# Score runs behind both tiles of a pair, and GpSimd's early groups spread over the first pairs

### Which function is being tuned?

```python
t = to_tokens(_gn(x))                       # n = 16384 pixels, 256 channels
k = _ln(proj(t + pos, Wk, bk), gK, bK)      # 8 heads of 32
v = _ln(proj(t,       Wv, bv), gV, bV)
q = proj(t + pos, Wq, bq)
scores = einsum('bhnd,bhne->bhde', k, v) / n
out = einsum('bhnd,bhde->bhne', q, scores)
y = x + from_tokens(_ln(out + out, g_ln, b_ln))
```

### What was edited?

Two orders change. TensorE issues a run of scores after both tiles of the pair at which it is due; before, it stood between the pair's first and second tile. On GpSimd the normalisation of group 9 moves from group step 1 of the pass to step 0, that of group 10 from step 2 to two tiles each at the ends of steps 1 and 2, and the low halves of groups 9 and 10 each move one step later, to steps 3 and 4. A step g contains the scalings of pairs 2g - 2 and 2g - 1. No instruction is added or taken away.

```diff
--- before.py
+++ after.py
@@ -63,6 +63,7 @@
 EARLY = 11
 POOL_EARLY = (3, 7, 9, 10)
 BEFORE_SECOND = 9
+POOL_STEPS = {0: (9, (0, 1, 2, 3)), 1: (10, (0, 1)), 2: (10, (2, 3))}
 FRONT = range(3, 6)
 LAGGED = 20
 FIRST_PART = (28, 24)
@@ -1176,17 +1177,18 @@
                 xg = x_again(g)[:, c, :]
                 pool.tensor_tensor(xg, xg, cols[:, 4, c:c + 1].broadcast_to([P, GPIX]), ALU.add).then_inc(x_biased, 1)
 
-            def early_normalise(g):
+            def early_normalise(g, tiles=range(GTILES)):
 
                 if g >= U0R:
 
                     pool.wait_ge(lo0_early, g - U0R + 1)
                 pool.wait_ge(gn_dve, CHAIN + 1)
-                for t in range(GTILES):
+                for t in tiles:
                     row, px = g * GTILES + t, slice(t * W, (t + 1) * W)
                     ins = pool.tensor_scalar(u0[g % U0R][:, px], xr[:, 0, g, px], grstd[:, 0:1], rowshift[:, row:row + 1],
                                              ALU.mult, ALU.add)
-                ins.then_inc(u0_pool, 1)
+                if GTILES - 1 in tiles:
+                    ins.then_inc(u0_pool, 1)
 
             early_normalise(POOL_EARLY[0])
             for g in range(BEFORE_SECOND):
@@ -1227,10 +1229,10 @@
                     halve_squares(PAIRS - 3)
                 if late_group(g) is not None:
                     late_low(late_group(g))
-                if 2 <= g < EARLY - BEFORE_SECOND + 2:
-                    early_low(BEFORE_SECOND + g - 2)
-                if 1 <= g < EARLY - BEFORE_SECOND + 1:
-                    early_normalise(BEFORE_SECOND + g - 1)
+                if 3 <= g < EARLY - BEFORE_SECOND + 3:
+                    early_low(BEFORE_SECOND + g - 3)
+                if g in POOL_STEPS:
+                    early_normalise(*POOL_STEPS[g])
             scale_v(PAIRS - 2)
             scale_first_tile(PAIRS - 1)
 
@@ -1350,10 +1352,10 @@
                         mm = project(p, t, c)
                     if t == 0 and p == PAIRS - 1:
                         mm.then_inc(tile_proj, 1)
-                    if t == 0 and p >= KVR:
-                        for older in scored_with(p):
-                            scores(older)
                 mm.then_inc(kv_proj, 1)
+                if p >= KVR:
+                    for older in scored_with(p):
+                        scores(older)
 
             def scores(p):
                 q = p % KVR
```

### Where does the old version spend its time?

One profiled execution on the slowest core, in us unless ns is written; L12 is line 12 of the kernel. 1 busy time (PEld: TensorE's weight loads), 2 busy tenths in 40 slices (PEclk: granted clock), 3 DMA queues, 4 the chain that ended last, 5 costly groups with the idle time before them and its releaser, 6 DMA issues.

```text
span 371.5 us, 10006 instructions; the slowest of 8 cores (369.5 to 371.5 us)
## 1 busy us (share of the span) xinstructions
PE 331.6 (89%) x3975; PEld 219.2 (59%) x3975; DVE 309.4 (83%) x700; ACT 295.0 (79%) x591; POOL 246.2 (66%) x281
## 2 busy tenths in 40 slices
PE   2502797999899999999999999999999999999994
PEld 2401453444355455555455554558999999999992
DVE  0789887899488899889888898867889889889895
ACT  1125767997799899999999997443999999999994
POOL 2224436499678887888878887650466766766893
PEclk9955598999899999999999999999999999999999
DMA  7999995235233243334322334539489999999746
GB/s 200 319 334 343 336 317 170 27 112 111 57 84 93 76 103 93 93 103 77 101 92 89 93 97 89 125 103 240 156 262 318 280 301 296 308 300 266 307 175 236
DMA packets 24238, 67.65 MB, mean 182 GB/s; under 512 B 2144, under 2 KB 10592, under 8 KB 22656
## 3 DMA queue, kind: packets, MB, share of 16 engines
q1 hardware_dynamic: 23728, 66.50, 59.6%
q10 hardware_dynamic: 416, 0.39, 0.3%
q0 software_dynamic: 48, 0.13, 0.1%
HBM read 50.10 MB, written 16.90 MB: 180 GB/s over the span
## 4 chain that ended last, share of the span: by engine, by line
PE 71%; DMA 15%; POOL 6%; DVE 4%; issue 1%; ACT 1%; SPq 1%; DVEq 0%; POOLq 0%
DMA x_image<-x_dram 15%; PE ps L1329 12%; PE ps L1330 12%; PE ps L1333 12%; PE ps L1419 7%; PE ps L1401 7%; PE ps L1399 7%; PE ps L1400 7%; PE ps L1367 4%; POOL kv L1166 3%; POOL x_image L1154 1%; PE ps L1298 1%; POOL u L1187 1%; DVE ssum L637 1%; POOL x_image L1150 1%
## 5 line engine op out<-in xcount | busy, mean ns | idle before, releaser
L1329 PE MATMUL ps<-wkv_hi,x_image 128*128 128x496 f16 x250 | 94.6, 378 | 0.9 <-POOL x_image L1150 0.9
L1330 PE MATMUL ps<-wkv_lo,x_image 128*128 128x496 f16 x250 | 94.6, 378 | 0.0
L1333 PE MATMUL ps<-wkv_hi,x_image 128*128 128x496 f16 x250 | 94.3, 377 | 0.0
L611 DVE TENSOR_TENSOR kv<-ps,kvtab 128x992 f32<-128x992 f32 x60 | 70.9, 1183 | 20.3 <-PE ps L1333 20.0
L937 ACT ACTIVATE sq<-kv 128x992 f32<-128x992 f32 x63 | 64.8, 1030 | 11.9 <-DVE kv L611 11.1
L637 DVE TENSOR_REDUCE ssum<-sq 128x32 f32<-128x992 f32 (+1 forms) x63 | 71.1, 1128 | 0.1
L1166 POOL TENSOR_TENSOR kv<-kv,factor 128x512 f32<-128x512 f32 x63 | 66.0, 1048 | 4.9
L1401 PE MATMUL ps<-sq,x_image 128*128 128x256 f16 x252 | 68.7, 273 | 0.0
L1400 PE MATMUL ps<-sq,x_image 128*128 128x256 f16 x252 | 68.7, 273 | 0.0
L1399 PE MATMUL ps<-sq,x_image 128*128 128x256 f16 x252 | 68.7, 273 | 0.0
L1172 POOL TENSOR_TENSOR x_image<-x_image,kv 128x1024 f32<-128x1024 f32 x21 | 49.5, 2359 | 20.6 <-ACT kv L1046 20.2
(11 more groups left out here) (177 smaller groups left out, 501.5 us busy)
## 6 DMA issues: line engine op xcount, KB each, us to landing
x_image<-x_dram SPq DMA_DIRECT2D x24, 1024.0 KB, 9.6
kvtab<-vrow_dram SPq DMA_DIRECT2D x61, 248.0 KB, 3.3
y_dram<-x_image SPq DMA_DIRECT2D x10, 1024.0 KB, 5.6
x_image<-x_dram SPq DMA_DIRECT2D x7, 512.0 KB, 19.6
kvtab<-x_dram SPq DMA_DIRECT2D x4, 512.0 KB, 3.8
y_dram<-kvtab SPq DMA_DIRECT2D x4, 512.0 KB, 5.1
kv<-x_dram SPq DMA_DIRECT2D x3, 512.0 KB, 8.1
y_dram<-kv SPq DMA_DIRECT2D x3, 512.0 KB, 5.9
```

Source lines behind the costliest of these rows:

```text
L611: dve.tensor_tensor(halves_of(kept_places(kv[q][:])), halves_of(heads(kv_ps[p % KVPS])), added, ALU.add).then_inc(kv_evac, 1)
L1329: pe.matmul(out, hi(c, g)[:, px], wkv_hi[:, c, :], start=c == (p in FRONT), stop=False)
L1330: pe.matmul(out, hi(c, g)[:, px], wkv_lo[:, c, :], start=False, stop=False)
L1333: return pe.matmul(out, lo(c, g)[:, px], wkv_hi[:, c, :], start=False, stop=c == CH - 1)
```

### How long did it take before?

| | |
|---|---|
| time, median of 3 runs | 374.1 us (373.37 to 393.43) |
| the profiled execution | 373.26 us, span of its slowest core 371.5 us |
| spans of the 8 cores | 369.5 to 371.5 us |
| busy share | TensorE 89%, VectorE 83%, ScalarE 79%, GpSimd 66% |
| TensorE busy from 104 to 232 us, core 7 | 128.00 of 128 us, granted clock 1.00 |
| a run of four pairs' scores at full clock | 1.28 us |
| a projection matmul at full clock | 0.21 us from one to the next |

### What did the forecast say?

TensorE, without a gap in the long middle, was the bound. 2.6 us of waits on every core, plus 1.7 us where the clock fell, left core 2 slowest at 368.1 us; 3.4 us shows: 370.6 us, range 368.4 to 373.0.

### Faster or slower?

New time over old: 0.9893, so faster.

The kernel takes 369.66 us (369.52 to 369.94, 4 runs) where it took 373.86 us: a ratio of 0.9893, 95% interval 0.9874 to 0.9912. The forecast was 370.6 us, in a range of 368.4 to 373.0 us. Some runs, one of these four of the kernel before (393.43 us) among them, are in a slower state that the medians count and the ratios leave out, so gains are taken from the ratios: 4.0 us here. The slowest core of the profiled execution spans 368.2 us instead of 371.5 us; the eight lie between 366.3 and 368.2 us.

What follows compares the result with a forecast made beforehand.

Steps and rivals of the forecast that it cites:

- three waits at the start of the pass: TensorE's waits for GpSimd's scaling of v, up to the scores of pair 7: 2.6 us in all, longest 2.0 us.
- The rival: Each of the 14 runs of scores gains; TensorE's order alone would take about 370 us, GpSimd's alone 373 us or more.
- the scaling of pair 7: On GpSimd, to end at 92.1 us instead of 94.6 us, after 2.9 us leave its chain; VectorE's reciprocal is the bound.
- TensorE asks 1.25 us later: TensorE asks for pair 7 half a pair later, 1.25 us less 0.6 us of two short waits: at about 93.3 us.
- the expected wait with TensorE's order alone: One wait of about 1.3 us before the scores of pair 7 stays, where there were 2.6 us in three.
- the lower clock: After the wait before pair 7's scores, some cores' TensorE clock falls; eight matmuls of 0.21 us, 1.7 us, are won there.
- cores without a fall: Cores whose clock stays up gain 2.6 us only; core 2 would go from 370.7 us to 368.1 us.
- The feared side effect: VectorE frees kv buffers later; a quarter of 1.28 us on each of 14 runs, 4.5 us, gives about 376 us; doubted.

### Why was the prediction right?

**The main cause.** The kernel was faster by 4.0 us (ratio 0.9893; medians 373.86 and 369.66 us) because TensorE no longer stalls for GpSimd's scaling of v in the first pairs of the key and value pass. The stall was 3.1 us on every core. On five of eight cores the 1.96 us of idle time at its end were also followed by a stretch at the lower of TensorE's two clock levels, which cost 1.7 us more (1.3 us on one of them). Between the scores at pair 8 and those at pair 16 the kernel before took up to 27.81 us on a core whose clock fell and 26.14 us on one whose clock did not; the kernel after takes 23.06 us on all eight.

**Where the stall was.** The prediction said that only TensorE's own stalls can be won, and that they lie in three waits at the start of the pass. This held: on its slowest core TensorE was busy for all of the 128 us from 104 us on before, and for all of the 124 us from 104 us on after. The rival was that every later run of scores gains, because a pair now reaches VectorE without a run between its tiles. With GpSimd's order alone changed VectorE still waited up to 1.4 us at the later runs (13.5 us in all against 13.2 us), and yet the kernel took 370.51 us, 2.7 us less than before by the ratio (0.9929). With TensorE's order alone VectorE's waits for projections fell to 6.3 us, and the kernel gained only 1.9 us (ratio 0.9948), what the stall and the clock account for. VectorE's waits beside a full TensorE were worth nothing here.

**GpSimd's side.** The prediction placed the scaling of pair 7 at 92.1 us instead of 94.6 us, bound by VectorE's reciprocal. Measured, with both kernels counted from their first scaling, were 92.1 us. Of the 2.9 us of work taken out of the chain, 2.5 us became time: GpSimd now waits some 0.15 us for VectorE's reciprocal before the factors of pairs 2 and 4. At pair 7 itself the bound was not the reciprocal but GpSimd's own low half, which by the profile ends 0.2 us behind it; the two are so close that the forecast time came out all the same.

**TensorE's side.** With the scores behind both tiles TensorE asks 1.25 us later for the same data, which was to cover what is left. The prediction had it ask at about 93.3 us; an estimate from the timeline (the run starts at 93.38 us, pair 7 is due three quarters of 1.28 us later, and 1.45 us come off for this core's late start) gives 92.9 us, still behind the 92.1 us. With this order alone a stall of 1.85 us stayed, with GpSimd's alone 0.62 us, with both none. The parts alone take 1.22 and 2.45 us off the stall, 3.67 us together, where there were 3.07 us; the other 0.6 us is slack, time by which pair 7 is now scaled before TensorE asks for it.

**The size of the wait.** This is the term of the sum that was mis-sized. The prediction took 2.6 us from the waits; the stall was 3.07 us. The profile's idle time before a matmul starts at the end of the last one, and that end is modelled: a matmul of 0.37 us is followed by the next after 0.21 us, and 64 score matmuls are shown as 0.76 us where the next instruction starts after 0.69 us. So each wait hides about 0.1 to 0.2 us. Starts against starts show it: 3.79 us where an undisturbed run takes 1.28 us, and 1.25 us where one takes 0.69 us. The Trainium skill, Perfetto Trace Analysis, section Identifying the Most-Contended Engine, says that the matmul busy share is not a good measure of how close a kernel is to the roofline, because matmuls are pipelined. No run here tests that measure, but the overlap is in this trace (0.37 us shown, 0.21 us apart), and it distorts the idle time beside it too. The same error made the expected wait with TensorE's order alone 1.3 us; 1.69 us were measured.

**The clock.** The prediction put the lower clock at 1.7 us, from eight matmuls fewer in 4 us; measured, 1.67 us between cores of one execution. Behind the wait the projection matmuls of such a core start 0.42 us apart instead of 0.21 us, half the full clock of 2.4 GHz. That the idle time caused it was tested: with nine matmuls put into the wait, which stayed as long, the granted clock was 1.00 on all eight cores, and the kernel took 372.64 us, 0.6 us less by the ratio (0.9985). The Trainium skill, TensorE: Matmul & The Clock Gate, section What's actually happening, says that a hardware block sets the clock by how busy the engine was of late; the traces agree, with 1.2 GHz behind the idle wait on five of eight cores and 2.4 GHz on all where it was filled.

**What of it shows in the time.** The prediction said that cores without a fall gain only the wait, and that the slowest of them sets the time: 3.4 us. With the stall at its true 3.07 us, the cores without a fall gained 3.1 us in the stretch and the others 4.4 to 4.75 us. The output part, from the first matmul that folds the scores to the end, took 123.08 us on average of the eight cores against 122.74 us, so 0.3 us was given back there; the cause is open. That the slowest core came out at 368.2 us, with 368.1 us forecast, is in part luck: the forecast meant core 2, which ended at 367.5 us. The slowest was core 6, which had entered the pass 1.5 us or more behind all others (its first run of scores started at 81.74 us, theirs at 79.22 to 80.21 us).

**The feared side effect.** The prediction's way to the other side was that a pair's buffer comes free only behind the scores, which now stand behind both tiles. VectorE's wait for scores does appear in the kernel after (5.2 us in ten waits of at most 0.5 us from 100 to 232 us), but its wait for projections fell from 13.2 to 6.2 us, and TensorE stayed without a gap. So it cost nothing.

```profile
DVE kv L612 <- PE ps L1335: 6.2, 8, 0.9
DVE kv L612 <- PE ps L1369: 5.2, 10, 0.5
```

### What carries over to other kernels?

Where one engine is full, look for the few waits at the start of its stage, before the buffers' slack has built up: here one stretch of some 13 us, with the lower clock behind it, held all the gain of a pass of some 185 us. Two cheap levers act on the two sides of such a wait: let the producer do its optional work in its idle time before the chain or after it, and let the consumer do what it has at hand first. Size the wait by starts of instructions against an undisturbed repetition, not by the idle time in front of a matmul, and add what the clock loses behind it, core by core.

### What did the runs show of the hardware?

The same idle time did not have the same effect on all cores: all eight cores had the wait of 1.96 us before, and the clock fell on five of them (0.60 to 0.75 in the lower of the stretches from 92 to 96 and from 96 to 100 us), not on the other three. Waits of 1.59 to 1.70 us, with TensorE's order alone, brought it down on none of the eight in the profiled execution; there the two short waits before it, 0.40 and 0.21 us, were gone too. What decides between the cores is open.
